# A third array for the expert sums, weight pairs loaded over freed row-product blocks, three-slot row buffers, and 64-row down products side by side

## What was changed

- The sums of stage 3 go to three arrays in DRAM instead of two. Expert number 2q + s adds to array (2q + s) mod 3, except in the last four pairs, where the arrays 0 and 1 are used as before. The third array starts as a copy of the zeroed second one, made in DRAM, and is read back at the end, ahead of the other two; TensorE and VectorE sum three arrays in place of two.
- The loads of the weight pairs 2, 3, 4 and 5 are issued during the last tiles of stage 2, each as soon as one more row expert's block is free, and ordered behind the landing of earlier loads.
- The row buffers of stage 2 (rows, indices, gate marks) have three slots in rotation in place of two and a last one; the loops of stages 2 and 3 are unrolled by 6 tiles and by 12 pairs to match.
- The two 128-row down products of a pair come first and the two 64-row ones behind them, one on partitions 0 to 63 and the other on 64 to 127.

```diff
--- before.py
+++ after.py
-        y_d = [nc.dram_tensor(f"y{s}_d", [T + P, D], F32, kind="Internal").ap() for s in range(2)]
+        y_d = [nc.dram_tensor(f"y{s}_d", [T + P, D], F32, kind="Internal").ap() for s in range(3)]
...
-        yodd = raw[:, 0:NT * D].rearrange("p (t d) -> p t d", t=NT)
-        ysum = raw[:, NT * D:2 * NT * D].rearrange("p (t d) -> p t d", t=NT)
+        ytwo, yone, ysum = (raw[:, n * NT * D:(n + 1) * NT * D].rearrange("p (t d) -> p t d", t=NT) for n in range(3))
...
-        def slot2(t, par_):
-            return 2 if isinstance(t, int) and t == NS - 1 else par_
-        tiles2 = [(NS + 1 - par_) // 2 for par_ in range(2)]
+        def slot(n):
+            return n % 3
+        def uses(i, n):
+            return 2 * i + n // 3
+        tiles2 = [(NS + 2 - o) // 3 for o in range(3)]
+        LOOP2 = range(4, 10)
+        assert 4 + 2 * len(LOOP2) == NT
...
-        LASTQ = NP - 1
...
+        def y_landed(eng, t):
+            eng.wait_ge(y_l[t // 2 % (NT // 4)], 16 * (t // (NT // 2) + 1))
+        def yo_landed(eng, y, t):
+            n = (2 - y) * (NT // OT) + t // OT
+            eng.wait_ge(yo_l[n % 2], 16 * (n // 2 + 1))
         def sum_of(t):
             return PB[t % PT][:, :] if on_pe(t) else ysum[:, t, :]
-        def before_add(q, s):
-            if isinstance(q, int) and q >= LASTQ:
-                return 0, 16 * (LASTQ + 2 * (q - LASTQ) + s)
-            return s, 16 * q
+        TURN = 3 * U
+        assert NP == 2 * U + 2 * TURN
+        def add_of(i, n, s):
+            if n < NP - U:
+                return (2 * n + s) % 3, 8 * i + (2 * n + s) // 3
+            done = [(2 * (NP - U) + 2 - y) // 3 for y in range(3)]
+            if n < NP - 1:
+                return s, done[s] + n - (NP - U)
+            return 0, done[0] + U - 1 + s
+        def adds_to(y):
+            return [sum(add_of(0, n, s)[0] == k for n in range(NP) for s in range(2)) for k in range(3)][y]
...
+            sp.wait_ge(init_d, 80)
+            sp.dma_start(y_d[2].rearrange("(n p) d -> p n d", p=P), y_d[1].rearrange("(n p) d -> p n d", p=P)).then_inc(init_d, 16)
...
-            load_residual(NS - 1, 0)
-            sp.wait_ge(dn_done, NS)
-            load_pair(2)
-            load_pair(3)
-            for par_ in range(2):
-                sp.wait_ge(scatm[par_], 16 * tiles2[par_])
-            sp.dma_start(chosen[:, :, :], chosen_d.rearrange("(p t) e -> p t e", t=NT)).then_inc(chosen_l, 16)
-            for q in range(U, RING):
-                if q > U:
-                    sp.wait_ge(tok_made, U)
-                for s in range(2):
-                    sp.wait_ge(wgu_l[q % U][s], 16)
-                sp.wait_ge(wd_l[q % U], 16)
-                sp.wait_ge(wr_l[q % U], 16)
-                load_pair(q)
+            def up_landed(q, s):
+                sp.wait_ge(wgu_l[q % U][s], 16 * (q // U + 1))
+            def down_landed(q):
+                sp.wait_ge(wd_l[q % U], 16 * (q // U + 1))
+                sp.wait_ge(wr_l[q % U], 16 * (q // U + 1))
+            for e in range(XE):
+                q = e + 2
+                sp.wait_ge(dn_done, NT + e)
+                if q >= U:
+                    up_landed(q - U, 0)
+                    up_landed(q - U, 1)
+                    down_landed(q - U)
+                up_landed(q - 1, 1)
+                load_up(q, q % U, 0)
+                down_landed(q - 1)
+                load_up(q, q % U, 1)
+                if e == 0:
+                    load_residual(NS - 1, 0)
+                up_landed(q, 0)
+                if q == RING - 1:
+                    for o in range(3):
+                        sp.wait_ge(scatm[o], 16 * tiles2[o])
+                    sp.dma_start(chosen[:, :, :], chosen_d.rearrange("(p t) e -> p t e", t=NT)).then_inc(chosen_l, 16)
+                load_down(q, q % U)
+                load_rest(q, q % U)
...
-            sp.wait_ge(added[1], 16 * LASTQ)
-            sp.wait_ge(dn3_done, 2 * (NP - U))
-            for n in range(NT // OT):
-                if n >= 2:
-                    sp.wait_ge(yo_l[n % 2], 16 * (n // 2))
-                sp.dma_start(yodd[:, n * OT:(n + 1) * OT, :],
-                             y_d[1][n * OT * P:(n + 1) * OT * P, :].rearrange("(n p) d -> p n d", p=P)).then_inc(yo_l[n % 2], 16)
-            sp.wait_ge(added[0], before_add(NP - 1, 1)[1] + 16)
+            for y in (2, 1):
+                sp.wait_ge(added[y], 16 * adds_to(y))
+                sp.wait_ge(dn3_done, 2 * (NP - U) if y == 2 else 2 * (NP - 2))
+                for t in range(0, NT, OT):
+                    if y == 1 or t >= 2 * OT:
+                        yo_landed(sp, y, t - 2 * OT)
+                    n = t // OT
+                    sp.dma_start((ytwo if y == 2 else yone)[:, t:t + OT, :],
+                                 y_d[y][t * P:(t + OT) * P, :].rearrange("(n p) d -> p n d", p=P)).then_inc(yo_l[n % 2], 16)
+            sp.wait_ge(added[0], 16 * adds_to(0))
             for g in range(NT // 2):
+                if g >= NT // 4:
+                    y_landed(sp, 2 * g - NT // 2)
                 sp.dma_start(ysum[:, 2 * g:2 * g + 2, :],
-                             y_d[0][2 * g * P:2 * (g + 1) * P, :].rearrange("(n p) d -> p n d", p=P)).then_inc(y_l[g], 16)
+                             y_d[0][2 * g * P:2 * (g + 1) * P, :].rearrange("(n p) d -> p n d", p=P)).then_inc(y_l[g % (NT // 4)], 16)
             for t in range(NT):
                 sp.wait_ge(yn3_made, t + 1)
-                sp.dma_start(out_h[t * P:(t + 1) * P, :], yodd[:, t, :]).then_inc(stored, 16)
+                sp.dma_start(out_h[t * P:(t + 1) * P, :], ytwo[:, t, :]).then_inc(stored, 16)
...
-                        last = nc.tensor.transpose(PB[2][:, k * P:(k + 1) * P], x2e[:, slot2(t - 1, 1 - par_), k * P:(k + 1) * P], ident)
+                        last = nc.tensor.transpose(PB[2][:, k * P:(k + 1) * P], x2e[:, slot(n - 1), k * P:(k + 1) * P], ident)
...
                 for s in range(2):
                     nc.tensor.matmul(PB[5 + s][:, :], hT[:, s * P:(s + 1) * P], weights_at(raw, q, 2 * WUP + s * D, D),
                                      start=True, stop=False)
+                for s in range(2):
                     h0, h1 = s * FR, (s + 1) * FR
                     nc.tensor.matmul(PB[5 + s][:, :], hT[h0:h1, 2 * P:3 * P], wrest[h0:h1, rest_at(r)],
                                      start=False, stop=True).then_inc(dn3_done, 1)
...
-                pe.wait_ge(yo_l[t // OT % 2], 16 * (t // OT // 2 + 1))
-                nc.tensor.matmul(PB[t][:, :], ident, yodd[:, t, :], start=True, stop=False)
+                yo_landed(pe, 2, t)
+                nc.tensor.matmul(PB[t][:, :], ident, ytwo[:, t, :], start=True, stop=False)
             for t in range(PT):
-                pe.wait_ge(y_l[t // 2], 16)
+                yo_landed(pe, 1, t)
+                nc.tensor.matmul(PB[t][:, :], ident, yone[:, t, :], start=False, stop=False)
+            for t in range(PT):
+                y_landed(pe, t)
                 nc.tensor.matmul(PB[t][:, :], ident, ysum[:, t, :], start=False, stop=True).then_inc(sum_done, 1)
             for t in range(PT, NT, 2):
                 pe.wait_ge(yn3_made, t - PT + 1)
-                pe.wait_ge(yo_l[t // OT % 2], 16 * (t // OT // 2 + 1))
-                nc.tensor.matmul(PB[t - PT][:, :], ident, yodd[:, t, :], start=True, stop=False)
-                pe.wait_ge(y_l[t // 2], 16)
+                pe.wait_ge(ysum_made, t - PT + 1)
+                nc.tensor.matmul(PB[t - PT][:, :], ident, yone[:, t, :], start=True, stop=False)
+                y_landed(pe, t)
                 nc.tensor.matmul(PB[t - PT][:, :], ident, ysum[:, t, :], start=False, stop=True).then_inc(sum_done, 1)
...
-                    o = slot2(t - 1, 1 - par_)
-                    if o < 2:
-                        wait_past(dve, scat2[o], 16 * pturn)
-                        wait_past(dve, scaty[o], 16 * pturn)
-                        wait_past(dve, scatm[o], 16 * pturn)
+                    o = slot(n - 1)
+                    wait_past(dve, scat2[o], 16 * uses(i, n - 1))
+                    wait_past(dve, scaty[o], 16 * uses(i, n - 1))
...
-            def additions(q, u):
-                for s in range(2):
-                    y, n = before_add(q - U, s)
-                    wait_past(dve, added[y], n + 16)
+            def additions(i, n):
+                q, u = TURN * i + n, n % U
+                if n >= U:
+                    for s in range(2):
+                        y, m = add_of(i, n - U, s)
+                        dve.wait_ge(added[y], 16 * m + 16)
                 dve.wait_ge(tok_made, q + 1)
...
-            for n in range(2):
-                dve.wait_ge(yo_l[n], 16 * (NT // OT // 2))
+            for t in range(PT, NT):
+                yo_landed(dve, 1, t)
+                V.tensor_tensor(yone[:, t, :], yone[:, t, :], ytwo[:, t, :], ALU.add).then_inc(ysum_made, 1)
             for t in range(NT + 2):
```

(138 more changed lines are left out.)

51 lines of the change are left out of this document (27 added, 24 removed).

## The program it belongs to

```python
# stage 1: linear recurrence over the sequence, 16 heads
states = scan(lambda prev, vt: lam * prev + vt, x @ Wv)
y = layernorm(q * states) * ln_g + ln_b
x = layernorm(x + (y * silu(x @ Wg)) @ Wo)
# stage 2: each token goes to one of 4 "row experts", chosen by its token id
# (g, u and down product all use the same 512 x 512 block of ctx)
x = layernorm(x + where(expert == e, (silu(x @ C[e].T) * (x @ C[e].T)) @ C[e], 0))
# stage 3: mixture of E=64 experts, top K=8, CAP=128 tokens each, H=512, I=192
w, sel = top_k(softmax(x @ gate_w.T), 8);  w = w / sum(w)
inp = tokens gathered per expert                       # (64, 128, 512)
h   = silu(inp @ wg) * (inp @ wu)                      # (64, 128, 192)
out = h @ wd                                           # (64, 128, 512)
y   = zeros(T, 512).at[tok].add(out * w)
x = layernorm(x + y)
```

## Baseline

| what | before |
|---|---|
| median of 3 runs | 808.03 us |
| span of the profiled execution | 809.9 us |
| PE (TensorE matmul) busy | 704.3 us, 87% |
| PEld (weight load) busy | 517.3 us, 64% |
| DVE busy | 476.4 us, 59% |
| POOL busy | 455.2 us, 56% |
| ACT busy | 342.4 us, 42% |
| DMA moved | 175.43 MB, mean 217 GB/s |
| 64-row down products (line 816), busy | 71.8 us |
| ACT at line 1374 idle for an addition to land | 66.7 us |
| first and last addition issued | 448.6 and 765.9 us |

### One profiled run, no edit

The page is one execution under the profiler, slowest core; times in us unless marked ns, Lnnn a source line. Parts: engine busy times, 40 slices in busy tenths (PEclk is TensorE's granted clock), DMA queues, the critical chain, the costliest instruction groups (busy, mean ns, idle before and its releaser), DMA issues.

```text
span 809.9 us, 12084 instructions
## 1 busy us (share of the span) xinstructions
PE 704.3 (87%) x3232; PEld 517.3 (64%) x3233; DVE 476.4 (59%) x1137; ACT 342.4 (42%) x492; POOL 455.2 (56%) x579
## 2 busy tenths in 40 slices
PE   5999999897839999999629999999999999988365
PEld 4778778676727888888518666666666666545122
DVE  5455345566625666666558777777677667654006
ACT  4233231333513333333315666666565545554105
POOL 1020323325322666676756777778888888887405
PEclk9999999999969999999859999999999999999768
DMA  9950400305156333343679999999999999999795
GB/s 358 371 213 0 156 2 27 131 7 202 66 193 210 121 109 129 128 133 124 226 258 328 320 292 315 283 292 305 307 307 288 308 296 303 314 296 248 135 336 229
DMA packets 80113, 175.43 MB, mean 217 GB/s; under 512 B 7624, under 2 KB 8142, under 8 KB 78544
## 3 DMA queue, kind: packets, MB, share of 16 engines
q1 hardware_dynamic: 60816, 125.78, 44.2%
q0 software_dynamic: 19264, 49.24, 24.1%
HBM read 130.54 MB, written 46.17 MB: 218 GB/s over the span
## 4 chain that ended last, share of the span: by engine, by line
PE 31%; DMA 22%; issue 18%; POOL 17%; DVE 7%; ACT 2%; POOLq 1%; SPq 0%; DVEq 0%; ACTq 0%
PE pb L575 11%; DMA y_d<-obuf,idx 10%; PE pb L790 5%; DMA y_d<-x1row,idx 5%; POOL gateT L1516 4%; PE pb L610 3%; POOL wgt L1525 3%; DMA raw<-y_d 3%; PE pb L700 2%; PE pb L816 2%; PE pb L813 2%; POOL y_d L1544 1%; DMA par<-par_h 1%; POOL chosen_d L1471 1%; PE pb L775 1%
## 5 line engine op out<-in xcount | busy, mean ns | idle before, releaser
L575 PE MATMUL pb<-parts 128*128 128x512 f32 x576 | 138.7, 397 | 13.5 <-ACT parts L1284 10.0
L1544 POOL DMA_INDIRECT y_d<-obuf,idx x64 | 108.2, 1690 | 45.0 <-issue 21.4
L575 PEld LDWEIGHTS pb<-parts 128*128 128x128 f32 x576 | 108.4, 191 | 36.7 <-ACT parts L1284 9.7
L700 PE MATMUL pb<-parts,z_hi 128*128 x456 | 112.9, 403 | 3.8 <-issue 2.6
L700 PEld LDWEIGHTS pb<-parts,z_hi 128*128 128x128 f32 x456 | 85.8, 191 | 25.1 <-issue 6.4
L1374 ACT ACTIVATE obuf<-pb,wgt 128x512 f32<-128x512 f32 x64 | 44.1, 688 | 107.0 <-DMA y_d<-obuf,idx 66.7
L1516 POOL DMA_INDIRECT gateT<-x_d,idx x48 | 65.4, 1363 | 25.5 <-issue 20.4
L813 PE MATMUL pb<-raw,hT 128*128 128x512 f32 x128 | 70.5, 632 | 2.6 <-ACT hT L1361 2.6
L816 PE MATMUL pb<-wrest,hT 64*128 64x512 f32 x128 | 71.8, 641 | 0.0
L790 PE MATMUL pb<-parts,x_r 128*128 128x384 f32 x256 | 55.7, 339 | 0.0
L1073 DVE TENSOR_TENSOR parts<-raw,z_hi 128x1536 f32 (+1 forms) x16 | 28.1, 1758 | 38.6 <-ACT z_hi L1345 38.6
(11 more groups left out here) (181 smaller groups left out, 1426.7 us busy)
## 6 DMA issues: line engine op xcount, KB each, us to landing
raw<-wffn_h SPq DMA_DIRECT2D x64, 768.0 KB, 8.2
raw<-wffn_h SPq DMA_DIRECT2D x32, 512.0 KB, 7.0
raw<-blocks_h SPq DMA_DIRECT2D x8, 1024.0 KB, 6.4
wrest<-wffn_h SPq DMA_DIRECT2D x32, 256.0 KB, 7.4
raw<-y_d SPq DMA_DIRECT2D x16, 512.0 KB, 7.3
xs_d<-z_raw SPq DMA_DIRECT2D x1, 4902.0 KB, 29.6
ubuf<-xs_d SPq DMA_DIRECT2D x19, 258.0 KB, 2.7
yT<-xs_d SPq DMA_DIRECT2D x19, 256.0 KB, 2.9
```

What stands on the lines that cost most here:

```text
L575: last = nc.tensor.matmul(bank[:, :], w[wp][:, k, m * P:(m + 1) * P], parts[:, bass.ds((b % 2) * BLOCK + xp + k * S, S)], start=(n + k == ...
L700: last = nc.tensor.matmul(bank[:, :], rows[xp][:, k * P:(k + 1) * P], parts[:, bass.ds(e * BLOCK + wp + k * D, D)], start=(n + k == 0), st ...
L1544: O.indirect_dma_start(y_d[y], bass.IndirectOffsetOnAxis(idx4[:, u, s:s + 1], 0), obuf[:, u % 2, s, :], None, bounds_check=T + P - 1, oob_ ...
```

## On the chip

Run time went up by 0.76%.

The changed kernel took 811.22 us (median of 20 runs, 806.36 to 815.80), the kernel before 807.64 us beside it (20 runs, 796.57 to 811.84): 1.0076 of the time before, 95% interval 1.0055 to 1.0096. It is a little slower, 3.6 us by the medians and some 6 us by the ratio, where 14 us less were forecast. The profiled execution took 814.71 us, its span is 812.9 us.

A forecast was written before the change was run, and what follows sets the result against it. The prediction took transfers to bound the expert stage and summed 7.6 + 2 + 4 + 1 - 1, about 14 us saved, to 794 us, range 778 to 807 us.

The forecast's parts named there:

- The expert stage is bound by its transfers, every pair waits on bytes in the end: Expert stage, about 430 to 755 us: transfers are the limit, the six-pair ring of weights starts full and is drained.
- About one pair of weights leaves the stage, 7.6 us: Earlier loads of pairs 2 to 5 take about 2.36 MB out of the saturated stretch, 7.6 us at 309 GB/s.
- The 64-row products may overlap, 2 us behind the last weights: In TensorE, products of 1.12 us each may overlap; two pairs' worth, 2 us, shows behind the last weights.
- A shorter queue of additions before the final load, 4 us: Before the final load, the third array shortens the additions' wait for earlier ones on their array, saving 4 us.
- the strongest way to the other side: Third array's read stretches four last additions from 5 to 9 us, early loads slow row scatters: 812 us; slower overall 0.07.
- 1 us in its sum: Cost of 4.2 MB more to read, mostly under the last pairs, and an early copy: 1 us against the gain.
- Gathers at the start of the stage with less beside them, 1 us: At the expert stage's start, gathers have less beside them, a gain of 1 us.

## Afterwards

### Why the prediction was wrong

The main cause of the measured outcome: in the changed kernel the pairs of the mixture stage move at the pace of GpSimd's instruction sequence, about 10.3 us for a pair (two gathers, two powers, two multiplications and two additions to the result arrays, nearly back to back, with few waits for another engine). That is no shorter than what a pair took before (9.95 us in the first 15, 10.52 us in the last 16). In the changed kernel's chain that ended last, from 440 to 745 us, GpSimd's instructions make up 32.6%, gaps in which nothing is waited for 30.6%, and landing weights 9.9%. So neither less TensorE time nor earlier weights shortened it. With the powers on GpSimd left out and nothing else changed, the first 15 pairs took 8.57 us each and the kernel 801.98 us (0.9929 of the kernel before, the changed kernel 1.0076). With 16 MB fewer to load between 460 and 740 us and GpSimd's work kept, the kernel took 812.50 us (1.0071), as long as the changed one. A second path is about as long, and which of the two ends last differs from trace to trace: the weights, loaded one transfer behind another, and then in the same queue the 16 parts of the third and the second array. It took back most of what a quicker GpSimd gave the early pairs, and the third array made it longer: with it 16 parts go out behind the weights, in 42 to 47 us, and without it 8, in 15.

Point by point:

- "The expert stage is bound by its transfers, every pair waits on bytes in the end" was read from a DMA share of 1.02 and from SyncE's 86 us of waiting for weights to land. This is the step that failed: it took the transfers for the one limit and had no place for GpSimd. The share was still 0.92 to 0.97 from 500 to 700 us with a fifth of the bytes taken away, so it did not say that the engines had no room. SyncE's waits are its own pacing of requests, 86.1 us again after the change, while the weights came earlier. What bears on the pace is who waits for the landed data. Here the reading had a part of the truth: before the change ScalarE waited 19.6 us for weights from 460 to 740 us. After it ScalarE waited for none, and TensorE waited longer for gathered rows to land instead, 30.8 us in place of 9.3, and those are issued by GpSimd, late.
- "About one pair of weights leaves the stage, 7.6 us": the weights did come earlier, the last request at 723.5 us in place of 736.2. None of it reached the pairs: the last pair's copy starts at 750.63 us in place of 750.41. The loads are a second limit close behind GpSimd. With less GpSimd work the last 16 pairs took 11.09 us, and with fewer bytes as well 10.34 us and the kernel 785.99 us. With the product order undone and GpSimd's work kept, landing weights already made up 85% of the chain that ended last from 440 to 745 us.
- "The 64-row products may overlap, 2 us behind the last weights": the overlap is complete, 71.8 us of busy time became 37.4. The Trainium skill, page "TensorE: Matmul & The Clock Gate", section "Part 3: Packing small matmuls — row/col tiling", has small products on distinct row groups run concurrently in the array; the trace agrees, here with 64 rows each and float32 operands. But undoing the order left the ratio at 1.0088 (1.0052 to 1.0124) beside 1.0076 and the pairs no slower (10.16 and 10.05 us in place of 10.31 and 10.29), so the saved time of TensorE did not reach the pairs. Whether 2 us came of it elsewhere is within the noise of the ratios.
- "A shorter queue of additions before the final load, 4 us": the sign was wrong. Within the stage landing additions went from 24.1% to 7.4% of the chain that ended last (440 to 745 us), but GpSimd was idle ahead of its additions for 29.9 us from 460 to 740 us, as long as before (30.0 us, 8.2 of them put down to a landing). The last four pairs use two arrays as before, so their queue was never shortened, and the read of the third array (4.2 MB) now lies beside these additions. The last addition ahead of the second array's load went out at 759.66 us in place of 756.50. This load begins at 764.49 us in place of 761.53, its last part goes out at 781.09 us in place of 776.52, and the span is 3 us longer. With the third array removed and all else kept the kernel took 808.34 us (1.0033, interval 0.9992 to 1.0074). The prediction named this read as the strongest way to the other side, for 812 us, and put it at 1 us in its sum. That 812 us lies so near the measured 811.22 us is in part luck: it was to come from four additions stretched from 5 to 9 us, and those in the chain took 6.49, 5.93 and 4.81 us to land, against 5.05, 5.11 and 5.02 before; and the early weight loads did not delay the first pair (431.35 us, 432.83 before).
- "Gathers at the start of the stage with less beside them, 1 us": pair 0 starts 1.5 us earlier in the one trace, but between 431.35 and 438.14 us in the traces of the kernels built from the changed one, so no run settles this term.
- GpSimd was left out of the sum altogether. Its row was there: 39.04 us busy in the 50 us from 500 to 550 us of the kernel before, where only TensorE's 50.00 was read. With the gaps between its instructions, about 2 us a pair, it was full too: from 507.28 to 517.02 us both TensorE and GpSimd had some 9.7 us to do for a pair, and the change shortened only one of them.

Part of GpSimd's time is waiting for VectorE. Where its instructions meet VectorE's subtraction of 1,536 columns they are stretched (the power, 0.60 us without it, takes 1.65 us on average beside it); with that subtraction cut into four the power beside it took 0.83 us, the first 15 pairs 9.32 us each, and the kernel 808.01 us (1.0014, 0.9968 to 1.0061). The Trainium skill, page "SBUF — State Buffer", section "SBUF: two separate sides", has VectorE and GpSimd take a shared pair of ports as an exclusive lock for a whole instruction, a VectorE operation with two SBUF inputs among those that hold it against a GpSimd operation that reads SBUF; the trace agrees, with 2.14 us for a power that began 0.01 us behind the 1.74 us operation.

Open: the first 15 pairs took longer with three arrays (9.95 us before, 10.31 after; 10.01 with the third removed), which single traces do not settle; how GpSimd's instructions fall against VectorE's differs from one kernel to the next. So it is not shown in full why the changed kernel is slower and not merely as fast. Open too is what is left between the kernel with two arrays and the kernel before (0.3%, its interval reaches to no difference); neither the early loads nor the three row slots were undone on their own. Open is also whether in the last pairs SyncE's order or the DMA engines hold back the weights. Waiting with the third array's read until the last additions have landed was not tried, and neither was two arrays together with less work on GpSimd.

### What to carry to other kernels

Before pricing a saving, add up every engine's sequence for one round of the loop, with the gaps between its instructions; an engine shown at 80% busy that hardly waits for anyone can be full. A DMA share near 1 and a queue that waits for its own earlier transfers do not show that bytes set the pace: look for who waits for the landed data. And put a read that can only be done at the end, such as that of one more partial sum, against the chain it will lie beside, not only against the room in its stretch.

### What the runs showed of the hardware

- Two float32 products of 64 rows on partitions 0 to 63 and 64 to 127, issued one behind the other into different PSUM banks, took 1.13 us together (24 of 27 pairs looked at from 460 to 740 us; the longest 1.73 us), where each took 1.12 us alone.
- GpSimd's indirect additions are stretched by a VectorE operation that reads two tensors of SBUF, like its arithmetic: 2.00 us on average beside one, up to 3.12 us, and 1.62 us without; with the operation cut into four, 1.68 us.
- With the pace set elsewhere, the mean granted clock fell to between 0.90 and 0.96 (of 2.4 GHz as 1.00) in four of six stretches from 455 to 740 us, in which TensorE rested for some microseconds; it was 1.00 in the other two, where TensorE rested as well, and before the change in all six. Values between 0.50 and 1.00 are means of the two levels, 1.2 and 2.4 GHz. With the clock back at 1.00 in five of the six, by the old product order, the kernel was no faster (815.47 us).
